# Squares on GpSimd instead of ScalarE, and decay scans inside their own batch

### Which function is being tuned?

```python
xn = layernorm(x)                                    # x: 4 x 256 x 256, fp32
# shared part of the ffn
h = square(relu(xn @ up_w))                          # 256 -> 1024
y = h @ down_w + (xn @ expert_weight) * routing_weights.sum(-1)
ffn = (y - mean(y)) * rsqrt(var(y) + eps) * gamma + beta
# mamba2 on rmsnorm(xn): 8 heads of 64, state 64
h_t = h_{t-1} * exp(dt_t * A) + dt_t * outer(x_t, B_t)
y_t = h_t @ C_t + D * x_t
a = rmsnorm(y * silu(z)) @ out_proj.T + xn
a = a + moe(rmsnorm(a))                              # 8 experts, top 2
out = x + a + ffn
```

### Which lines change?

The four squares of a batch are made by GpSimd with a product of the tile with itself, where ScalarE made them with its Square function. The first of them stands ahead of the wait for `ssq2_ready`, the other three at the end of GpSimd's batch. `BEFORE` is gone: all eight decays of a batch are made in VectorE's body of that batch, each ahead of the product of the head before.

```diff
-        BEFORE = (2, RING, RING, RING)
 # GpSimd
+            def square(i, q):
+                gp.wait_ge(s["relu_ready"], i * PAIRS + q + 1)
+                uq = u[:, 2 * q:2 * q + 2, :]
+                gp.tensor_tensor(uq, uq, uq, ALU.mult).then_inc(s["sq_ready"], 1)
...
                 .then_inc(s["wo_ready"], 1)
+            for q in range(PAIRS):
+                square(0, q)
             ln_pow(3, 2 * HALF, TILES - 2 * HALF)
...
                 norm_pow(b + 1, rssm[:], ssq[:], s["ssq_ready"], s["rssm_ready"])
+                if not last:
+                    square(i, 0)
...
                 if b == LASTB - 1:
                     scaled_ffn(chain, b)
                     residuals(chain, b)
                     base(chain, b)
+                if not last:
+                    for q in range(1, PAIRS):
+                        square(i, q)
 # ScalarE
-            def squares(i):
-                for q in range(PAIRS):
-                    act.wait_ge(s["relu_ready"], PAIRS * i + q + 1)
-                    uq = u[:, 2 * q:2 * q + 2, :].rearrange("p a t -> p (a t)")
-                    act.activation(uq, uq, ACT.Square).then_inc(s["sq_ready"], 1)
...
                     relu(i, 2)
                     relu(i, 3)
-                    squares(i)
 # VectorE
-                ve.wait_ge(s["G_ps"], b + 1)
-                for hd in range(BEFORE[b] - 1):
-                    times_G(hd)
-                for hd in range(BEFORE[b], NH):
-                    decay(b, hd)
-                    times_G(hd - 1)
+                for hd in range(NH):
+                    decay(hd)
+                    if hd == 0:
+                        ve.wait_ge(s["G_ps"], b + 1)
+                    else:
+                        times_G(hd - 1)
...
                     .then_inc(s["ssq_ready"], 1)
                 if not last:
-                    decay(i, 0)
                     ffn_norm(b)
...
-                if not last:
-                    decay(i, 1)
                 if ahead:
                     ln_apply(i + 1, False)
-                if not last:
-                    decay(i, 2)
-                    decay(i, 3)
...
-            for hd in range(BEFORE[0]):
-                decay(0, hd)
```

More of the change, by code:

```diff
@@ L713, in _ @@
             relu(0, 3)
-            squares(0)
             def body(b, last):
@@ L1389, in slots_of @@
                     .then_inc(s["vtab_ready"], 1)
[L1391 to L1400, removed]
             def body(b, last, ahead):
@@ L1410, in body, with decay @@
                                      ALU.mult).then_inc(s["xdt_ready"], 1)
+                def decay(hd):
+                    if hd % (NH // 2) == 0:
+                        ve.wait_ge(s[f"dab{hd // (NH // 2)}_ready"], 16 * (b + 1))
+                    if hd >= RING:
+                        ve.wait_ge(s["y_ps"], NH * b + hd - RING + 1)
+                    f = dab[:, hd * SEQ:(hd + 1) * SEQ]
+                    to = L[:, hd % RING, :]
+                    ve.tensor_tensor_scan(to[:, 0:SEQ], f, eye[:], 0.0, ALU.mult, ALU.add)
+                    ve.tensor_tensor_scan(to[:, SEQ:SB], f[:, P:SEQ], ident, 0.0, ALU.mult, ALU.add)\
+                        .then_inc(s["L_ready"], 1)
                 def times_G(hd):
```

### Where does the old version spend its time?

How to read it: one execution, slowest core, us unless ns; L and a number is a source line. 1 busy time by engine, 2 the same in 40 slices (tenths; PEclk the granted TensorE clock), 3 DMA queues, 4 the chain that set the end, 5 groups by cost and what they waited for, 6 DMA issues and landing times.

```text
span 312.5 us, 5048 instructions
## 1 busy us (share of the span) xinstructions
PE 278.0 (89%) x1758; PEld 244.6 (78%) x1758; DVE 242.9 (78%) x603; ACT 158.2 (51%) x299; POOL 134.1 (43%) x165
## 2 busy tenths in 40 slices
PE   0999989999899989997694679999999999999990
PEld 0888868877688867886373469999999999999990
DVE  3369974986659866599999959998999797979730
ACT  1666447284372852739118316565655564647400
POOL 6370061110671115717205383454767384843361
PEclk9999999999999999999999659999999999999996
DMA  6967902200051000501100113467566565743042
GB/s 233 367 213 247 414 15 57 82 0 0 0 167 36 0 0 0 189 14 35 36 0 34 31 48 109 146 200 215 170 189 171 179 175 172 188 158 40 5 51 24
DMA packets 14038, 34.45 MB, mean 110 GB/s; under 512 B 1664, under 2 KB 9664, under 8 KB 11968
## 3 DMA queue, kind: packets, MB, share of 16 engines
q1 hardware_dynamic: 10176, 29.41, 26.4%
q0 software_dynamic: 3712, 4.72, 9.2%
q10 hardware_dynamic: 128, 0.03, 0.1%
HBM read 28.89 MB, written 5.28 MB: 109 GB/s over the span
## 4 chain that ended last, share of the span: by engine, by line
PE 51%; DVE 27%; ACT 8%; issue 5%; POOL 3%; DMA 3%; ACTq 1%; POOLq 0%; DVEq 0%
PE bank L825 23%; PE bank L1108 12%; PE bank L927 5%; DVE dense L1276 5%; DVE dense L1398 3%; PE bank L990 2%; POOL out L545 2%; DVE hs_lo_all L1568 2%; ACT dense L658 2%; DVE dense L1416 2%; DVE w_lo L1319 2%; DVE dense L1399 2%; DVE hs_hi_all L1566 2%; PE bank L1085 1%; PE bank L1138 1%
## 5 line engine op out<-in xcount | busy, mean ns | idle before, releaser
L545 POOL DMA_INDIRECT out<-eo,slot x24 | 36.7, 1529 | 42.1 <-DVE eo L1572 35.1
L779 ACT ACTIVATE hs_all<-bank 128x288 f32<-128x288 f32 x64 | 26.3, 411 | 32.9 <-PE bank L825 28.7
L825 PE MATMUL bank<-xT_hi,w_hi 128*128 128x288 f32 x122 | 37.0, 303 | 0.1
L825 PE MATMUL bank<-xT_hi,w_lo 128*128 128x288 f32 x122 | 36.2, 297 | 0.0
L825 PE MATMUL bank<-xT_lo,w_hi 128*128 128x288 f32 x122 | 35.8, 294 | 0.0
L535 POOL DMA_INDIRECT xg<-xf_s,slot x24 | 28.8, 1198 | 15.6 <-issue 6.6
L825 PE MATMUL bank<-xhT,dense 128*128 128x256 f32 x144 | 35.0, 403 | 0.0
L927 PE MATMUL bank<-keep 128*128 128x256 f32 x128 | 34.7, 409 | 0.0
L1108 PE MATMUL bank<-hs_hi_all,w_hi 128*128 128x288 f32 x112 | 34.6, 309 | 0.0
L1108 PE MATMUL bank<-hs_hi_all,w_lo 128*128 128x288 f32 x112 | 33.1, 295 | 0.0
L1108 PE MATMUL bank<-hs_lo_all,w_hi 128*128 128x288 f32 x112 | 33.0, 295 | 0.0
(11 more groups left out here) (232 smaller groups left out, 634.6 us busy)
## 6 DMA issues: line engine op xcount, KB each, us to landing
wraw<-in_w SPq DMA_DIRECT2D x16, 1024.0 KB, 5.6
dense<-da_s SPq DMA_DIRECT2D x8, 512.0 KB, 4.5
dense<-in_in_projT SPq DMA_DIRECT2D x1, 1160.0 KB, 6.0
keep<-in_up SPq DMA_DIRECT2D x1, 1024.0 KB, 8.1
keep<-in_down SPq DMA_DIRECT2D x1, 1024.0 KB, 10.8
xf_s<-xf SPq DMA_DIRECT2D x4, 256.0 KB, 2.2
out<-shn SPq DMA_DIRECT2D x4, 256.0 KB, 2.2
x<-in_x SPq DMA_DIRECT2D x2, 256.0 KB, 5.7
```

What stands on the lines that cost most here:

```text
L545: gp.indirect_dma_start(out, bass.IndirectOffsetOnAxis(ap=rows_of(t, c), axis=0), eo[0:SUBS[c], t % 2, c, :], None, compute_op=ALU.add)\
L779: act.activation(hs[:, f, 0:n], pH[f % 3][:, 0:n], ACT.Silu).then_inc(s["hs_ready"], 1)
L825: ins = pe.matmul(out_, l, r, start=(n == 0), stop=(n == len(pairs) - 1))
```

### How fast was the old version?

| | |
|---|---|
| median of 3 runs | 316.77 us (314.43 to 317.84) |
| the profiled execution | 314.43 us, its span 312.5 us |
| PE busy | 278.0 us, 89% of the span |
| VectorE (DVE) busy | 242.9 us, 78% |
| ScalarE (ACT) busy | 158.2 us, 51% |
| GpSimd (POOL) busy | 134.1 us, 43% |
| the chain that ended last | PE 51%, DVE 27%, ACT 8%, issue 5%, POOL 3%, DMA 3% |

### What was expected?

The prediction took each batch's path to run in turn over VectorE's decay scans, TensorE's pair products and the projections. Its terms 1.4 + 1.8 + 4.5 = 7.7 us gave 324.5 us, range 319.5 to 329.

### Did it help?

Change in run time: +2.6%.

The changed kernel takes 325.1 us (median of 4 runs, 323.11 to 326.14), the kernel before 316.06 us in the same count (median of 4, 314.43 to 317.84). The ratio is 1.0262, with a 95% interval of 1.0219 to 1.0305: slower by 9.0 us.

What follows compares the result with a forecast made beforehand.

Steps and rivals of the forecast that it cites:

- The squares are neutral in the middle batches: Batches 1 and 2: GpSimd's last square ends near 107.9 us, as ScalarE's did at 107.88, so the move costs nothing.
- GpSimd is free there: Batches 1 and 2: reason given why squares of 1.27 us on GpSimd end no later than ScalarE's.
- A decay with its product costs 1.37 us: VectorE: decay plus product 1.37 us, product alone about 0.48, so a decay is 0.9 us.
- VectorE's idle takes most of four decays: Ahead of the fifth decay: 2.47 us of VectorE idle absorbs most of four decays' 3.6 us.
- 1.2 us stays: Batches 1 and 2: about 1.2 us of the four decays is left over after VectorE's idle.
- 0.3 comes back: Batches 1 and 2: some 0.3 us saved as the scan ahead of the norm goes, leaving 0.9 us each.
- Batch 0 costs 1.4 us: First batch: no such gain and two decays less made before, so 1.4 us more.
- The last batch costs 4.5 us: Last batch: TensorE waits for three GpSimd squares taking turns with scans, then decay 2; 4.5 us, between 4.1 and some 7.
- The 154 us forecast for the squares: Last batch: squares end at 152.2 us at the earliest, nearer 154 because scans and squares take turns.
- 4.1: Last batch: cost in us of the squares alone, three at 1.28 us behind GpSimd's product ending at 148.34; the lower bound.
- The sum was 7.7 us: Whole kernel: 1.4 for batch 0, 1.8 for batches 1 and 2, 4.5 for the last, giving 324.5 us.
- The way to the other side: Rival: early squares, idle takes all decays, each batch 0.5 us shorter, 315.5 us; chance within 1% 0.09, faster 0.03.

### Why the prediction came true, and where its terms were off

The prediction was 324.5 us (319.5 to 329), slower; measured were 325.1 us and a ratio of 1.0262 (1.0219 to 1.0305). The main cause of the slowdown: in the last of the four batches the four decays of the recurrence, no longer made ahead, stand where GpSimd is still busy with products of SBUF tiles (the last of the residual block, four products for the output of the batch before, and then three squares), and the two engines' instructions hold each other. TensorE's first pair of heads then comes 8.28 us after the batch's first input product, where it was 3.56. With the residual block's four products moved away it was 5.25: 1.69 us are the decays themselves, 3.03 us the holding. Of the holding 1.11 us were there with the decays moved alone, the squares still on ScalarE (6.36 us); 1.92 came with the squares. Another 1.35 us of the last batch are lost behind it, 0.97 of them while TensorE, idle for 6.09 us, works at a granted clock of 0.57: four matmuls took 2.08 us and not 1.13. What the other 0.38 are is open. That batch is 6.1 of the 8.6 us by which the experts start later.

Point by point:

- The squares are neutral in the middle batches: true with the change, where in batch 2 they end at 109.35 us and VectorE starts its first decay at 109.88; with the decays moved and the squares left on ScalarE batches 1 and 2 had the same length (38.60 us). But the reason given, that GpSimd is free there, was not enough. With the squares on GpSimd and the decays still made ahead the kernel took 330.37 us against 317.09, since squares and scans then met at the end of a batch, a decay of 0.9 us took 2.57, and the batches were 2.6 to 5.3 us longer. With the squares there and only two decays ahead the batches were 38.8 us long again (38.1 before, 38.6 with the change). The neutrality hung on the second half of the change, which the prediction did not see.
- A decay with its product costs 1.37 us, VectorE's idle takes most of four decays, 1.2 us stays, and 0.3 comes back: the steps were right, the sizes a little off. Batches 1 and 2 gained 0.52 and 0.55 us in length, not 0.9: the third pair came 1.0 us later, and 0.5 came back between it and the next batch's input product.
- Batch 0 costs 1.4 us: 2.03 less the 0.59 by which it started sooner is 1.44. Part of this agreement is luck, for 1.0 us of it is one issue of a transfer on ScalarE's queue that took 1.3 us and not 0.3, a term that the prediction does not have. It stood in this batch alone, and in the profiles of all five experiments too (the two issues together took 1.3 to 1.8 us, 0.62 in the kernel before); why stays open.
- The last batch costs 4.5 us, with squares and scans in turn: that squares and scans hold each other was right, and moving the residual block away shows it. The first pair came 4.72 us later. But what ended last was mistaken: the prediction lets TensorE wait for the squares, and these were done at 153.90 us, 1.46 us ahead of the pair, which the second decay product released. (The 154 us forecast for the squares were on the clock of the kernel before, 9.4 us after the input product; measured were 6.8.) With the squares put ahead of the residual block, done at 148.39 us, the pair came no sooner (9.17 us after the input product, 8.28 with the change). The squares would hold the pair by themselves where the decays are made ahead (6.85 us with the squares moved alone), but 3.29 us and not 4.1, for they took 1.02 us without scans and not 1.28. That 4.5 stands so near 4.72 is in part luck. The term was still too small, since it ended at the first pair: the whole batch cost 6.07 us. The slower clock after the long idle was missing from the sum.
- The sum was 7.7 us; the profiled executions show 8.6 up to the experts' first gather, the medians 9.0.
- The way to the other side (VectorE's idle takes all decays and each batch is shorter): no batch was shorter, in no run.

The scans' being held is shown by their durations in all seven kernels, the one before among them, where a short scan beside a product of GpSimd took 1.42 us. The Trainium skill, page "SBUF — State Buffer", section "Who interferes with whom", states that a VectorE instruction with two SBUF inputs and a GpSimd instruction that reads SBUF block each other for a whole instruction, and that one with at most one SBUF input does not contend outside the two-port modes. The trace agrees: the scan, which reads the decays and the identity from SBUF, took 1.43 us and not 0.40 beside a product of GpSimd, while the input product, which reads one operand from PSUM, took 1.29 us with and without one beside it.

Open is why TensorE's clock falls a second time. With the decays moved alone it was back at 1.00 from 160 to 161 us and at 0.50 from 163 to 166. The stretch from the third pair to the first gather took 22.8 us there, while with the change and with the squares moved alone, both at 1.00 in the first microseconds of that stretch, it took 21.3. With the squares ahead of the residual block and with two decays ahead the clock fell again too, and the stretch took 22.4 us. None of these three has the block of the batch before in that stretch. With the block moved there the stretch took 24.1 us, and no run tells its meetings with the last decay from the clock. No experiment varied what makes the clock fall again.

### What carries over to other kernels?

Before moving an instruction to GpSimd because it is idle there, look at what VectorE does in the same microseconds: scans whose two inputs both lie in SBUF were held here, and so was `tensor_scalar` from SBUF to SBUF; products with an operand in PSUM were not. Do not add up the halves of a change that moves work on both of these engines (here 13.3 and 6.1 us made 9.0), and look at the first and last turn of a loop by themselves, since their lists of work differ. Where a wait of TensorE grows to several microseconds, look for a slower clock behind it and give it a term of the sum.

### What did the runs show of the hardware?

- GpSimd's product of a 128x512 fp32 tile with itself took 1.02 us back to back (two in 2.04), that of two different tiles 1.27; ScalarE's Square took 0.55 (four in 2.20).
- Not only two-input instructions were held: VectorE's `tensor_scalar` from SBUF to SBUF (two of 128x256) took 1.27 us beside a square and 0.61 without, and the norm 1.43 us and not 0.71. The same section of the Trainium skill counts `tensor_scalar` among the instructions that can take the shared ports in a two-port mode; the trace agrees.
- With work queued on both engines they alternated instruction by instruction. In the last batch of the changed kernel three squares took 3.64 us and not 3.06, and the block product ahead of them 1.66 and not 1.27, together 0.97 us; the four scans from 149.15 to 154.45 took 5.09 us and not the 2.18 (twice 0.40 and 0.69) of free ones. In this meeting VectorE, with the shorter instructions, lost three times as much as GpSimd.
- TensorE stood idle 3.06 us ahead of the first pair with the residual block moved, 4.17 with the decays alone and 6.09 with the change, and was then granted 0.66, 0.57 and 0.57 in the window from 155 to 160 us; after 1.37 us in the kernel before it stayed at 1.00. The length of one idle does not tell it alone: in the kernel before the clock was still 1.00 after 2.59 us of idle ahead of the third pair, while with the squares moved alone it was 0.50 from 71 to 76 us, though no idle between 62 and 72 us was longer than 1.73 us.
